# Keys at the head of the drain's steps, a query stack moved ahead of a wait, and a mean taken in halves

## What was changed

There are four edits. On SyncE, in the last block of a batch, `queries` (the stack of the high part) is issued before the wait for the last output-projection weight instead of after it. In the drain, a step's key quarter moves from TensorE's last place in the step, ahead of the values, to the place behind the output projection and ahead of the transposes; its high and low parts are made in the same step instead of the next, and the copy of the values stays one step behind and moves ahead of the quantisation on ScalarE. On VectorE `ps_wo = (ps_wo - mean) * gamma` is made in two halves of 256 columns, one ahead of the wait for the square root of the variance, the other at the old place. In the start, the third and fourth quarters of the second group's keys use buffers 1 and 0 of `hi` and `lo` instead of 0 and 1.

```diff
--- before.py
+++ after.py
@@ -51,6 +51,7 @@
 PAR_SLOT = 4
 W_CHUNK = 11
 KEY_STEP = NT - 1
+SECOND = (0, 1, 1, 0)
 
 
 
@@ -293,14 +294,15 @@
                 for r, part in enumerate(parts):
                     sp.dma_start(dst[HD * r:HD * r + HD].bitcast(F32), part.bitcast(F32)).then_inc(done, 16)
 
-            def keys_quarter(stage, b, s, t):
-
+            def keys_quarter(stage, b, s, t, slot=None):
+
+                k = t % 2 if slot is None else slot
                 if t < 2:
                     wait_alone(sp, vproj, stage * NQB + t + 1, passed)
                     load_x(xk[:, t], batch_of(b, s * NQB), t + 2).then_inc(xk_ld[t], 16)
                 wait_alone(sp, k_hi, stage * NQB + t + 1, passed)
                 sp.wait_ge(k_lo, stage * NQB + t + 1)
-                stack(kst[s % 2][:, :, t * QB:(t + 1) * QB], (hi[:, t % 2], lo[:, t % 2], hi[:, t % 2]), k_stk[t % 2])
+                stack(kst[s % 2][:, :, t * QB:(t + 1) * QB], (hi[:, k], lo[:, k], hi[:, k]), k_stk[t % 2])
 
             def block_quarter(stage, b, s, t):
 
@@ -399,8 +401,8 @@
                         load_context(bb, s + 3)
                     if 0 <= s - AGE[LN3] < NT:
                         store(bb, s - AGE[LN3])
-                    if not last and 0 < s - KEY_STEP <= NQB:
-                        keys_quarter(bb * NG + NG + 1, bb, NG + 1, s - KEY_STEP - 1)
+                    if not last and 0 <= s - KEY_STEP < NQB:
+                        keys_quarter(bb * NG + NG + 1, bb, NG + 1, s - KEY_STEP)
 
             sp.dma_start(rows[0:1, 8:10, :], band.rearrange("a (b n) -> a b n", b=2)).then_inc(band_ld, 16)
             sp.dma_start(bias[:], bqkv).then_inc(bias_ld, 16)
@@ -430,7 +432,7 @@
             low_queries(0, 0)
             next_queries(0, 0)
             for t in range(NQB):
-                keys_quarter(1, 0, 1, t)
+                keys_quarter(1, 0, 1, t, SECOND[t])
                 if t == 1:
                     queries(1, 1)
                     low_queries(1, 1)
@@ -449,11 +451,12 @@
                         block_quarter((n >> 2) + 1, (n >> 4) & (NB - 1), s + 1, i % NQB)
                     if i == NBLK - 1:
                         load_parameters(n, last)
-                    if i == NBLK - 1:
-                        load_last_projection(n)
                     wait_alone(sp, sc, (n + 1) * (HG * NKC), passed)
                     if not (last and i >= NBLK - 2):
                         queries(n + 2, i + 2)
+                    if i == NBLK - 1:
+                        load_last_projection(n)
+                    if not (last and i >= NBLK - 2):
                         low_queries(n + 2, i + 2)
                     if i == NBLK - 1:
                         load_second_tile((n >> 4) & (NB - 1), last)
@@ -629,6 +632,15 @@
                                              start=h == 0, stop=False)
                         pe.wait_ge(c_xb, bb * NT + (t + 1))
                         nc.tensor.matmul(ps_wo[t % 3], ident[:], tXB[t % 2], start=False, stop=True).then_inc(c_wo, 1)
+                    t = s - KEY_STEP
+                    if not last and 0 <= t < NQB:
+                        stage = bb * NG + (NG + 1)
+                        if t == 0:
+                            pe.wait_ge(wkv_ld, (stage + 1) * 32)
+                            pe.wait_ge(c_y, bb * NT + (NT - 2))
+                        else:
+                            pe.wait_ge(k_lo, stage * NQB + t)
+                        keys_of(stage, t, ps_wo[(NT - 3) % 3])
                     t = s - 3
                     if 0 <= t < NT:
                         pe.wait_ge(c_q, bb * NT + (t + 1))
@@ -672,12 +684,6 @@
                     if not last and 0 <= t < NQB:
                         stage = bb * NG + (NG + 1)
                         if t == 0:
-                            pe.wait_ge(wkv_ld, (stage + 1) * 32)
-                            pe.wait_ge(c_y, bb * NT + (NT - 2))
-                        else:
-                            pe.wait_ge(k_lo, stage * NQB + t)
-                        keys_of(stage, t, ps_wo[(NT - 3) % 3])
-                        if t == 0:
                             pe.wait_ge(c_y, bb * NT + (NT - 1))
                         else:
                             pe.wait_ge(v_cp, stage * NQB + t)
@@ -760,11 +766,12 @@
                 for t in range(NQB):
                     if t == 0 and q is not None:
                         act.wait_ge(q_stk, q * NSTK)
+                    k = t % 2 if q is None else SECOND[t]
                     if t >= 2:
-                        act.wait_ge(k_stk[t % 2], stage * (2 * NSTK) + NSTK)
-                    if t == 2 and q is not None:
+                        act.wait_ge(k_stk[k], stage * (2 * NSTK) + NSTK)
+                    if t >= 2 and q is not None and k == 0:
                         act.wait_ge(q_stk, (q + 1) * NSTK)
-                    keys_of(stage, s, t, kbank)
+                    keys_of(stage, s, t, kbank, k)
                     values_of(stage, s, t, vbank)
                     if t == 1 and q is not None:
                         act.wait_ge(k_stk[0], stage * (2 * NSTK) + NSTK)
@@ -803,7 +810,7 @@
                     p = c // 2 if c % 2 == 1 else None
                     if p == 1 and not (last and i >= NBLK - 2):
                         if i == 0:
-                            act.wait_ge(k_stk[0], (stage + 2) * (2 * NSTK))
+                            act.wait_ge(k_stk[1 if n == 0 else 0], (stage + 2) * (2 * NSTK))
                         queries(n + 2, i + 2, ps_z[:, :])
                     if projects(i, last) and p == QUARTER_PAIR:
                         t = i % NQB
@@ -837,7 +844,7 @@
                         act.wait_ge(c_rs, bb * (STEPS - 1) + s)
                         nc.scalar.activation(tO[t % NST], tO[t % NST], ACT.Identity, scale=lnv[:, s % 2, LN3, 1:2],
                                              bias=lnv[:, s % 2, LN3, 4:5]).then_inc(c_o, 1)
-                    t = s - KEY_STEP - 1
+                    t = s - KEY_STEP
                     if not last and 0 <= t < NQB:
                         stage = bb * NG + (NG + 1)
                         if t < 2:
@@ -845,6 +852,9 @@
                         else:
                             act.wait_ge(k_stk[t % 2], stage * (2 * NSTK) + NSTK)
                         keys_of(stage, NG + 1, t, ps_wo[(NT - 3) % 3])
+                    t = s - KEY_STEP - 1
+                    if not last and 0 <= t < NQB:
+                        values_of(bb * NG + (NG + 1), NG + 1, t, ps_wo[(NT - 2) % 3])
                     t = s - 3
                     if 0 <= t < NT:
                         act.wait_ge(c_sc, bb * NT + (t + 1))
@@ -863,9 +873,6 @@
                             act.wait_ge(c_h, bb * NT + (t - 1))
                         act.wait_ge(c_wt, bb * NT + (t + 1))
                         nc.scalar.activation(tHT[t % 2], ps_ht, ACT.Copy).then_inc(c_wtc, 1)
-                    t = s - KEY_STEP - 1
-                    if not last and 0 <= t < NQB:
-                        values_of(bb * NG + (NG + 1), NG + 1, t, ps_wo[(NT - 2) % 3])
 
             act.sem_inc(oz_cp, 1)
             act.wait_ge(cst_ok, 2)
@@ -928,11 +935,11 @@
                 if t == 0:
                     dve.wait_ge(q_stk, NSTK)
                 dve.wait_ge(k_hi, NQB + t + 1)
-                if t == 2:
+                if t >= 2 and SECOND[t] == 0:
                     dve.wait_ge(q_stk, 2 * NSTK)
                 if t >= 2:
-                    dve.wait_ge(k_stk[t % 2], 2 * NSTK + NSTK)
-                low_part(lo[:, t % 2], hi[:, t % 2], 1, 1, ps_z[:, :]).then_inc(k_lo, 1)
+                    dve.wait_ge(k_stk[SECOND[t]], 2 * NSTK + NSTK)
+                low_part(lo[:, SECOND[t]], hi[:, SECOND[t]], 1, 1, ps_z[:, :]).then_inc(k_lo, 1)
 
             def maxima(f, i=None, last=False, first=False):
                 for u in range(UNITS):
@@ -976,6 +983,12 @@
                     def own():
                         dve.wait_ge(c_dve, bb * total + marks[0])
 
+                    def centre(y, half):
+                        part = slice(half * (D // 2), (half + 1) * (D // 2))
+                        nc.vector.scalar_tensor_tensor(out=ps_wo[y % 3][:, part], in0=ps_wo[y % 3][:, part],
+                                                       scalar=mv[:, LN1, 0:1], in1=gam[:, part],
+                                                       op0=ALU.subtract, op1=ALU.mult).then_inc(c_ng, 1)
+
                     q, f, y = s - 3, s - 4, s - 1
                     norms = norms_of(s)
                     if norms:
@@ -986,6 +999,9 @@
                             dve.wait_ge(c_x1, bb * NT + (s - 1 - AGE[LN2]))
                         if 0 <= s - 2 - AGE[LN3] < NT:
                             dve.wait_ge(c_o, bb * NT + (s - 1 - AGE[LN3]))
+                        if 0 <= y < NT:
+                            dve.wait_ge(c_mv, bb * (3 * NT) + moments_by(s))
+                            centre(y, 0)
```

(7 more changed lines are left out.)

## The program it belongs to

```python
q, k_, v = (x @ W.T + b, split into 16 heads)
scores = einsum('bqhd,bkhd->bhqk', q, k_) / sqrt(32) + bias     # -inf on the top 3 of 1024 columns
ctx = einsum('bhqk,bkhd->bqhd', softmax(scores), v)
y = x + ctx @ Wo.T + bo
a = layernorm(y) * gamma + beta                                  # LN1
x = layernorm(x + a)                                             # LN2 (x + a is formed by the kernel in one pass)
xh = x @ hadamard(512) / sqrt(512)
xq = clip(round(xh / s), -8, 7) * s,  s = max(|xh|) / 7 per row
x = layernorm(x + xq @ ternary(W_ffn).T)                         # LN3
```

## Baseline

| | before |
|---|---|
| median of 3 | 4688.91 us (4688.58 to 4694.65) |
| profiled execution: its time, its span | 4689.32 us, 4687.4 us |
| TensorE matmul busy | 4528.7 us (97%) |
| VectorE busy | 3331.9 us (71%) |
| ScalarE busy | 2528.7 us (54%) |
| GpSimd busy | 3642.7 us (78%) |
| chain of waits, by engine | PE 67%, POOL 20%, DVE 7% |
| mean granted TensorE clock | 0.986 of full |

### Its profile

One profiled execution on the slowest core, in us unless ns is written; L12 is line 12 of the kernel. 1 busy time (PEld: TensorE's weight loads), 2 busy tenths in 40 slices (PEclk: granted clock), 3 DMA queues, 4 the chain that ended last, 5 costly groups with the idle time before them and its releaser, 6 DMA issues.

```text
span 4687.4 us, 65375 instructions
## 1 busy us (share of the span) xinstructions
PE 4528.7 (97%) x24114; PEld 2416.8 (52%) x24152; DVE 3331.9 (71%) x5886; ACT 2528.7 (54%) x4890; POOL 3642.7 (78%) x1215
## 2 busy tenths in 40 slices
PE   7999999999899999999999999999989999999987
PEld 4545555554555555555454555555545555555434
DVE  5777777677777677777777777776786777777728
ACT  1555555554555555555455555555545555555545
POOL 1788888887488888888758888888865888888885
PEclk9999999999999999999999999999999999999998
DMA  8213333334421333333341233233434123332112
GB/s 174 73 41 73 71 65 71 70 66 111 110 66 41 65 72 70 73 73 74 107 108 42 57 73 69 65 77 62 94 96 111 42 57 62 75 66 62 30 54 75
DMA packets 245776, 344.89 MB, mean 74 GB/s; under 512 B 14801, under 2 KB 100561, under 8 KB 245458
## 3 DMA queue, kind: packets, MB, share of 16 engines
q1 hardware_dynamic: 243282, 339.68, 32.5%
q10 hardware_dynamic: 2176, 1.05, 0.2%
HBM read 205.33 MB, written 33.55 MB: 51 GB/s over the span
## 4 chain that ended last, share of the span: by engine, by line
PE 67%; POOL 20%; DVE 7%; ACT 2%; issue 2%; DMA 2%; SPq 0%; DVEq 0%; POOLq 0%; ACTq 0%
POOL acc L1139 20%; PE ps_m L529 16%; PE ps_s L544 15%; PE ps_o L574 15%; PE ps_z L516 5%; PE ps_z L549 4%; PE ps_z L484 4%; PE ps_m L490 4%; ACT prob L793 1%; PE ps_s L484 1%; PE ps_s L490 1%; PE ps_s L628 1%; DVE prob L1036 1%; DVE ps_m L1026 1%; DVE ps_s L1010 1%
## 5 line engine op out<-in xcount | busy, mean ns | idle before, releaser
L1139 POOL TENSOR_TENSOR acc<-acc,prob 128x2048 f32<-128x2048 f32 x624 | 2859.0, 4582 | 139.3 <-ACT prob L793 65.1
L950 DVE TENSOR_REDUCE umax<-ps_m 128x1 f32<-128x512 f32 x4071 | 2484.6, 683 | 654.3 <-PE ps_m L529 654.3
L793 ACT ACTIVATE prob<-ps_s 128x512 f32<-128x512 f32 x4096 | 2063.6, 625 | 866.8 <-PE ps_s L544 850.5
L529 PE MATMUL ps_m<-kst,qst 97*128 97x512 f32 x4071 | 1722.5, 424 | 8.7 <-DVE umax L950 5.4
L544 PE MATMUL ps_s<-qst,kst 99*128 99x512 f32 x4096 | 1597.2, 411 | 23.6 <-ACT prob L793 18.8
L529 PEld LDWEIGHTS ps_m<-kst,qst 97*128 97x128 f32 x4071 | 768.7, 189 | 579.7 <-DVE umax L950 366.7
L544 PEld LDWEIGHTS ps_s<-qst,kst 99*128 99x128 f32 x4096 | 776.8, 190 | 391.8 <-ACT prob L793 245.2
L574 PE MATMUL ps_o<-prob,vst 128*32 128x512 f32 x8192 | 975.1, 599 | 0.0
L1139 POOL TENSOR_TENSOR acc<-prob 128x2048 f32<-128x2048 f32 x64 | 291.2, 4550 | 322.6 <-ACT prob L793 322.6
L574 PEld LDWEIGHTS ps_o<-prob,vst 128*32 128x32 f32 x8192 | 227.7, 109 | 480.2 <-issue 292.2
L962 DVE RECIPROCAL zinv<-ps_z 128x512 f32<-128x512 f32 x64 | 214.9, 3358 | 272.7 <-PE ps_z L549 272.7
(11 more groups left out here) (123 smaller groups left out, 2558.4 us busy)
## 6 DMA issues: line engine op xcount, KB each, us to landing
xk<-in_xT_dram SPq DMA_DIRECT2D x66, 1024.0 KB, 8.7
xq<-in_xT_dram SPq DMA_DIRECT2D x65, 1024.0 KB, 5.9
kst<-hi SPq DMA_DIRECT2D x128, 256.0 KB, 6.8
qst<-hi SPq DMA_DIRECT2D x128, 256.0 KB, 5.6
wq<-in_wT_dram SPq DMA_DIRECT2D x65, 256.0 KB, 6.2
kst<-lo SPq DMA_DIRECT2D x64, 256.0 KB, 5.6
qst<-lo SPq DMA_DIRECT2D x64, 256.0 KB, 6.8
ctxT_dram<-obuf SPq DMA_DIRECT2D x64, 256.0 KB, 2.4
```

What stands on the lines that cost most here:

```text
L529: nc.tensor.matmul(first_banks[u % len(first_banks)] if first else ps_m[:, u % NMB, :], qst[k % 2][0:RSTACK, h, qt * P:(qt + 1) * P], kst[ ...
L793: nc.scalar.activation(prob[:, c % NPB, h, :], ps_s[:, (i * HG * NKC + HG * c + h) % NSB, :], ACT.Exp, scale=SCALE).then_inc(ex, 1)
L950: nc.vector.tensor_reduce(umax[:, m, kb:kb + 1], bank, AX.X, ALU.max).then_inc(mred, 1)
L1139: nc.gpsimd.tensor_tensor(acc[:], a, prob[:, c % NPB], ALU.add).then_inc(padd, 1)
```

## On the chip

Run time went up by 0.53%.

The changed kernel is slower: 4713.63 us (median of 5, 4711.75 to 4717.85) against 4688.91 us before; the ratio is 1.0053, with a 95% interval of 1.0038 to 1.0067. That is 24.7 us.

A forecast was written before the change was run, and what follows sets the result against it. The drain was to carry the main part, its ordinary steps bounded by a GpSimd-TensorE loop nearly as tight as VectorE; +15 +5 -3 -6 -6 = +5 us gave 4694 us, range 4679 to 4708 us.

The forecast's parts named there:

- the keys' place: Drain, TensorE: keys at the step's head save 3.6 us in step 15, idle 3 us in steps 16-18; +15 us.
- TensorE's clock: Drain: where TensorE idles it may fall to half clock, adding 1 to 2 us a step; +5 us allowed in all.
- the split mean: Ordinary drain steps, VectorE: half the mean fits the gap before the root; 3 us saved over some 52 steps.
- the query stack: SyncE's queue at batch end: stack leaves 2.3 us earlier, second tile gains about 2.1 us in three batches; 6 us saved.
- the start: Kernel start: third quarter's high part no longer waits until 106.64 us for the query stack; 4 to 9, taken as 6 us.
- VectorE's 13 us: Ordinary drain steps: if VectorE alone limits them, the split mean returns 0.25 us a step; this case gives 4679 us.
- a loop through GpSimd and TensorE: Ordinary drain steps: loop over two steps, through the projection to the next statistics, leaves about 0.06 us a step of slack.

## Afterwards

### Why the prediction was wrong

The prediction said 4694 us, within a range of 4679 to 4708 us, for a sum of +15 us for the keys' place, +5 us for TensorE's clock, -3 us for the split mean, -6 us for the query stack and -6 us for the start. Measured: 4713.6 us, 24.7 us slower than before. The sum pointed to a loss and its mechanism was right, but two terms of it were not: the clock cost three times what was put down, and no run shows a gain from the query stack.

**The main cause** is the place of the key projection. It was moved ahead of the transposes in TensorE's order, while ScalarE's work for these transposes, the quantised rows, stayed behind ScalarE's own wait for the keys, with the values' copy put ahead of it too. So TensorE ended the keys, idled 2.7 us for ScalarE, and did so in steps 16 to 18 of three drains. With this part of the change alone the kernel took 0.69% longer than before, and with everything but this part 0.08% less. With TensorE's order left as changed and only ScalarE's two quantisation passes put ahead of its wait for the keys and of the values' copy, the kernel took 0.17% less than before: the order on ScalarE, not the long product at the head of the step, was what cost.

**The keys' direct price** was given as 5 us a batch, 15 us: 3 us idle in each of three steps, less 3.6 us saved in step 15. With three unused products in the wait, so that TensorE's clock stayed up and nothing but the wait was left, steps 15 to 20 of the three drains took 18.2 us longer than with the keys put back, and the timed kernel 14 us. The term was right to about 3 us, though its saving was not: the waits were 2.7 us each, but the idle time in step 15 fell only from 4.0 to 2.2 us, since ScalarE's order held back the transposes there too (with the quantisation put first it was 0.25 us).

**The clock's price is the term that was mis-sized.** It was put at 5 us in all, beside 1 to 2 us a step, which over nine steps would itself have been 9 to 18 us; the smaller figure went into the sum without a row behind it. Measured, it is 15 us: the same kernel with the wait filled was 0.32% faster (1.0021 against 1.0053 of the time before), and steps 15 to 20 were 15.0 us shorter. Behind the idle time the four short groups of matmuls took 4.03 us instead of 2.90 us. Behind the last wait of the drain the values' product took 5.33 us instead of 3.74 us, the first 2.8 us of it at a granted clock of 0.50, 1.2 GHz. The profile before had shown the effect: behind an idle time of 4 us in step 15 the clock was 0.50, and the transposes took 1.12 us instead of 0.66 us. The Trainium skill, in "TensorE: Matmul & The Clock Gate", Part 1, says that the halved clock is the default and that activity releases it; the trace agrees, with a clock of 1.00 over steps 16 to 18 as soon as the wait was filled.

**The query stack** was to let the second tile of tokens start 2.1 us earlier in each of three batches, 6 us. No gain shows: with the stack alone put back the kernel took 1.0055 of the time before, with it 1.0053. The intervals of these two alone would leave room for 6 us, but the profiles show what became of it. In the first three drains the step that needs the second tile took 16.7 us in sum instead of 24.6 us, and the part ahead of it 29.8 us instead of 20.2 us; up to step 4 it was 89.6 us both times. The prediction looked at the wait that the stack left and not at the transfer that it overtook. The last weight of the output projection, issued behind the two transfers of 256 KB, landed after 7.3 us (median) instead of 4.2 us, and with the stack put back after 3.4 us. The first tile's projection, which needs that weight, began 2.9 us after the start of ScalarE's copy of the last context in the first drain, against 0.35 us before. That the two transfers slow the weight is inferred from the order and the landing times.

**The split mean** was to give 3 us instead of VectorE's 13 us, because a loop through GpSimd and TensorE had almost no slack; no row shows the 0.06 us of slack from which the 3 us were worked out. That VectorE alone does not set the ordinary step was right: before, VectorE idled 0.46 us in it, and with that gap filled the step stayed at 7.52 us. The link named was wrong. The tighter one is between GpSimd and VectorE directly: VectorE's first small product behind the square root of the variance, of two SBUF operands, came 0.2 us earlier against the end of GpSimd's running addition than before and then took 0.38 us instead of 0.17 us, ending 0.02 us behind that addition. GpSimd's next work, the sums and differences of the Hadamard product, waits for the norm that this product begins: it starts 1.75 us behind the addition, before and after the change. With the product's operands split between SBUF and PSUM, in the kernel with the keys put back, the step fell to 7.31 us and 14 us came back. In the Trainium skill, "SBUF — State Buffer", section "Who interferes with whom", a VectorE instruction with two SBUF inputs contends with a GpSimd instruction that reads SBUF, for ports that are an exclusive lock; the trace agrees, with the 0.02 us above and with 0.16 us for a product of 3 columns with one operand in PSUM. With the keys put back and the operands left in SBUF, steps 15 to 20 of the three drains took 1.9 us less than before the change; of its other edits only the split mean bears on them.

**The start** was to give 6 us, and its term was about right: the third quarter's high part came at 102.6 us instead of 106.6 us, and the first exponentials 3.6 us earlier.

By the timed runs the keys' new place cost 29 us, 14 us for the wait and 15 us for the clock, and the other three edits together gave 3 to 4 us. That is 25 us, against the 24.7 us measured. Of the 20 us by which the prediction fell short, 10 us are the clock's and 6 us the query stack's.

### What to carry to other kernels

When work is moved to another place in one engine's order, follow each of the other engines' orders too: a pass that other work needs must not be left behind that engine's wait for what was moved. Price a new idle time on TensorE twice, once as the wait and once as the matmuls behind it at half clock, which here cost about as much again (15 us beside 14 to 18 us). When an early issue is won for one transfer, look at what stood ahead of it in the queue and who waits for that.

### What the runs showed of the hardware

A VectorE product of 3 columns is held for as long as GpSimd's addition still runs if both its operands are in SBUF: in the four drains after the change it started under a running addition in 54 of 80 steps, and ended 0.02 to 0.09 us behind it, in the longest case after 1.14 us; with one operand in PSUM it took 0.16 us. Behind all nine idle times of 2.7 us TensorE's granted clock was between 0.50 and 0.65 over the next 4.1 us; behind the three of 2.2 us it was 1.00 once, and 0.71 and 0.58. Three products without a use in the nine waits, 2.7 us of TensorE time each time, kept the clock at 1.00 and made the kernel 15 us faster.
